# A graph network's contraction over two units and 256 columns at once

**Profiler page.** One profiled execution on the slowest core, in us unless ns is written; L12 is line 12 of the kernel. 1 busy time (PEld: TensorE's weight loads), 2 busy tenths in 40 slices (PEclk: granted clock), 3 DMA queues, 4 the chain that ended last, 5 costly groups with the idle time before them and its releaser, 6 DMA issues.

```text
span 2467.0 us, 93157 instructions
## 1 busy us (share of the span) xinstructions
PE 2436.7 (99%) x33472; PEld 2391.4 (97%) x33472; DVE 2363.9 (96%) x8910; ACT 2323.6 (94%) x5761; POOL 789.7 (32%) x2058
## 2 busy tenths in 40 slices
PE   7999999999999999999999999999999999999997
PEld 6999999999999999999999999999999999999997
DVE  7999999999999999999999999999999999999996
ACT  7999999999999999999999999999999999999996
POOL 2233333332333333323333333233333332333332
PEclk9999999999999999999999999999999999999999
DMA  0000000000000000000000000000000000000000
GB/s 24 6 9 4 9 9 4 9 7 6 9 4 9 9 4 9 8 5 9 4 9 9 4 9 8 5 9 4 9 9 4 9 8 5 9 4 9 9 1 5
DMA packets 38467, 17.64 MB, mean 7 GB/s; under 512 B 4528, under 2 KB 38448, under 8 KB 38448
## 3 DMA queue, kind: packets, MB, share of 16 engines
q1 hardware_dynamic: 37584, 17.06, 2.4%
q10 hardware_dynamic: 864, 0.33, 0.1%
HBM read 13.18 MB, written 4.19 MB: 7 GB/s over the span
## 4 chain that ended last, share of the span: by engine, by line
PE 98%; ACT 1%; issue 0%; DVE 0%; POOL 0%; DMA 0%; SPq 0%; POOLq 0%; DVEq 0%
PE ring L670 74%; PE contr L686 20%; PE contr L695 1%; PE misc L715 1%; PE misc L716 1%; PE misc L707 1%; PE misc L703 1%; ACT a L568 0%; ACT h L559 0%; PE misc L711 0%; DMA betar<-in_beta 0%; SPq L233 0%; DVE h L397 0%; DVE st L405 0%; POOL l0rs L269 0%
## 5 line engine op out<-in xcount | busy, mean ns | idle before, releaser
L670 PE MATMUL ring<-w2m,h 128*128 128x128 f32 x16384 | 1897.8, 276 | 2.4 <-DVE h L397 2.4
L670 PEld LDWEIGHTS ring<-w2m,h 128*128 128x128 f32 x16384 | 1862.5, 192 | 16.0 <-issue 15.8
L405 DVE BATCH_NORM_STATS2 st<-a 128x6 f32<-128x256 f32 x4096 | 1436.1, 410 | 75.2 <-ACT a L568 63.6
L559 ACT ACTIVATE h<-uv 128x128 f32<-128x128 f32 x4096 | 1313.2, 411 | 0.1
L568 ACT ACTIVATE a<-ring 128x1024 f32<-128x1024 f32 x1024 | 1141.4, 1115 | 111.1 <-PE ring L670 111.1
L397 DVE TENSOR_SCALAR h<-uv 128x128 f32<-128x128 f32 x4096 | 953.6, 289 | 2.7 <-ACT uv L576 2.7
L686 PE MATMUL contr<-a,z 128*32 128x128 f32 x16384 | 501.7, 278 | 6.7 <-POOL z L305 6.7
L686 PEld LDWEIGHTS contr<-a,z 128*32 128x32 f32 x16384 | 465.1, 108 | 23.1 <-POOL z L305 6.9
L289 POOL TENSOR_TENSOR nw<-y,var 128x64 f32<-128x64 f32 x128 | 46.0, 360 | 824.1 <-ACT y L594 824.1
L278 POOL TENSOR_SCALAR sq<-st,b2len,sums 128x64 f32<-128x64 f32 x128 | 92.2, 721 | 244.7 <-DVE st L405 244.7
L328 POOL TENSOR_SCALAR eprs<-epmv 128x1 f32<-128x1 f32 x64 | 18.8, 294 | 246.4 <-DVE epmv L451 246.4
(11 more groups left out here) (63 smaller groups left out, 847.8 us busy)
## 6 DMA issues: line engine op xcount, KB each, us to landing
nodes<-in_x SPq DMA_DIRECT2D x64, 64.0 KB, 1.7
adjn<-in_adj SPq DMA_DIRECT2D x64, 64.0 KB, 1.9
adjt<-in_adj_t SPq DMA_DIRECT2D x64, 64.0 KB, 1.8
out<-adjn SPq DMA_DIRECT2D x64, 64.0 KB, 1.6
ident<-in_ident ACTq DMA_DIRECT2D x1, 64.0 KB, 2.1
w0t<-in_w_t ACTq DMA_DIRECT2D x1, 64.0 KB, 2.3
b0r<-in_b ACTq DMA_DIRECT2D x1, 64.0 KB, 2.9
w2raw<-in_w SPq DMA_DIRECT2D x1, 64.0 KB, 2.8
```

The lines of the kernel that those rows point to most:

```text
L405: last = ve.bn_stats(st[:, n0:n0 + 2, :].rearrange("p e c -> p (e c)"), a[:, g, 2 * b * HID:2 * b * HID + 2 * HID])
L559: last = ac.activation(h[:, p % HRING, half * UNITS + e, :], uv[:, late, 1, :], ACT.Relu, bias=uv[:, late, 0, i:i + 1])
L670: last = pe.matmul(ring[:, 2 * TURN[p] + half, HID * e:HID * (e + 1)], h[:, p % HRING, half * UNITS + e, :], w2m[:, :], start=True, stop=True)
```

**Timings so far.**

- time, median of 3: 2469.62 us (2468.88 to 2470.0)
- the profiled execution: its own time: 2469.01 us
- its span: 2467.0 us
- granted TensorE clock: 0.998
- TensorE (PE) busy: 2436.7 us, 99%
- VectorE (DVE) busy: 2363.9 us, 96%
- ScalarE (ACT) busy: 2323.6 us, 94%
- GpSimd (POOL) busy: 789.7 us, 32%
- chain that ended last: PE 98%: products L670 74%, contraction L686 20%, b2 L695 1%

**Task.**

```python
hi = einsum('bsh,hk->bsk', x, W1[:H])
hj = einsum('bsh,hk->bsk', x, W1[H:])
h = relu(hi[:, :, None, :] + hj[:, None, :, :] + b1)
y = einsum('bijk,kl->bijl', h, W2) + b2
y = _layernorm(y, gamma, beta)
out = einsum('bij,bijh->bih', adj, y)
x = _layernorm(x + out)
```

**Modification.** A matmul of the contraction now takes two units' weight columns as its stationary side, in the same window of 32, and both units' rows of `a`, 256 columns, as its moving side. Each output row of `contr` then holds 256 columns, and only 128 of them belong to that row's unit: the first 128 for even nodes, the others for odd ones. VectorE picks them with two masked reads (`pick_even`, `pick_odd`) into `acc`; the second also leaves the row sum, for which there was a reduction before, and `scale_gamma` reads `acc` in SBUF. b2 is added in four column tiles of 32 rows and 256 columns. `z` is half as large, and GpSimd writes it by pairs of columns. TensorE's next graph waits for `acc_sum` rather than for `ep_gamma`.

```diff
     TILT = 1.0 / 8.0
     ZW = 32
-    ZP = ZW - 1
+    ZP = ZW - 2
     EPS = 1e-5
     PE_SUPPORT = 3
...
         b0r = sb("b0r", [N, F])
         b2raw = sb("b2raw", [N, HID])
         b2c = sb("b2c", [N, HID])
+        b2two = sb("b2two", [N, 2, HID])
+        parity = sb("parity", [N, 2])
+        acc = sb("acc", [N, 2, HID])
         gammar = sb("gammar", [N, HID])
         betar = sb("betar", [N, HID])
         neghalf = sb("neghalf", [N, 1])
...
         lnv = sb("lnv", [N, HALFN])
         y0 = sb("y0", [N, HALFN])
         nw = sb("nw", [N, 4, HALFN])
-        z = sb("z", [N, ZP + ZW * N])
+        z = sb("z", [N, ZP + ZW * (N // 2)])
         wn = sb("wn", [N, COLG, GROUPS // COLG, UNITS])
         accsum = sb("accsum", [N, 2])
         ep = sb("ep", [N, 4, HID])
...
         uv_late = sem("uv_late")
         summed = sem("summed")
+        picking = sem("picking")
         acc_sum = sem("acc_sum")
         acc_mean = sem("acc_mean")
         ep_beta = sem("ep_beta")
...
                                  y0[:, :].rearrange("p (c q e) -> p q c e", q=COLG, e=UNITS), ALU.mult).then_inc(nw_w, 1)
                 gp.wait_ge(nw_w, k)
                 gp.wait_ge(nw_c, k)
-                z_v = z[:, ZW * half * HALFN:ZW * (half + 1) * HALFN].rearrange("p (u r) -> p u r", r=ZW)[:, :, ZP:ZW]
-                gp.tensor_tensor(z_v, nw[:, 3, :].unsqueeze(2), nw[:, 2, :].unsqueeze(2), ALU.mult).then_inc(w_ready, 1)
+                z_v = z[:, ZW * half * HALFN // 2:ZW * (half + 1) * HALFN // 2].rearrange("p (u r) -> p u r", r=ZW)[:, :, ZP:ZW]
+                gp.tensor_tensor(z_v, nw[:, 3, :].rearrange("p (u r) -> p u r", r=2), nw[:, 2, :].rearrange("p (u r) -> p u r", r=2), ALU.mult).then_inc(w_ready, 1)
             def weights_by_node(s, half):
                 C = HALF // COLG
...
                 ve.wait_ge(l0_rstd, s)
                 ve.tensor_scalar(x1s[:, :], l0[:, 1, :], l0mv[:, 0:1], l0rs[:, 1:2], ALU.subtract, ALU.mult).then_inc(x1_ready, 1)
-            def sum_row(s):
+            def pick_even(s):
                 ve.wait_ge(summed, s)
-                ve.reduce_sum(accsum[:, 0:1], contr[:, 0:HID], mybir.AxisListType.X).then_inc(acc_sum, 1)
+                ve.tensor_scalar(acc[:, 0, :], contr[:, 0:HID], parity[:, 0:1], None, ALU.mult).then_inc(picking, 1)
+
+            def pick_odd(s):
+                ve.wait_ge(picking, s)
+                ve.scalar_tensor_tensor(acc[:, 1, :], contr[:, HID:2 * HID], parity[:, 1:2], acc[:, 0, :], ALU.mult, ALU.add,
+                                        accum_out=accsum[:, 0:1]).then_inc(acc_sum, 1)
             def level(s):
                 ve.wait_ge(acc_sum, s)
...
             def scale_gamma(s):
                 ve.wait_ge(acc_mean, s)
-                ve.scalar_tensor_tensor(ep[:, 1, :], contr[:, 0:HID], accsum[:, 1:2], gammar[:, :], ALU.add, ALU.mult).then_inc(ep_gamma, 1)
+                ve.scalar_tensor_tensor(ep[:, 1, :], acc[:, 1, :], accsum[:, 1:2], gammar[:, :], ALU.add, ALU.mult).then_inc(ep_gamma, 1)
             def end_stats(s):
                 ve.wait_ge(ep_sum, s)
...
                     for part in range(4):
                         if p > 0 or not first:
                             take_stats(done, part)
-                        if p == 11 and part == 1 and not first:
-                            sum_row(s - 1)
+                        if p == 11 and part == 0 and not first:
+                            pick_even(s - 1)
+                        if p == 11 and part == 2 and not first:
+                            pick_odd(s - 1)
                 if last:
                     end_stats(s - 1)
                     end_aggr(s - 1)
...
             ve.wait_ge(w2s, 5)
             ve.tensor_scalar(w2m[:, :], w2c[:, :], w2tilt[:, :], None, ALU.add).then_inc(w2s, 1)
+            ve.tensor_tensor(parity[:, :], diag4[:, 0:2], diag4[:, 2:4], ALU.add).then_inc(b2s, 1)
+            for e in range(2):
+                ve.tensor_scalar(b2two[:, e, :], b2raw[:, :], sums[:, 1:2], None, ALU.add).then_inc(b2s, 1)
             ve.wait_ge(consts_l0, N_CONST_L0)
             scale_linear(1)
             residual(1, 1)
...
             ve.wait_ge(a_moved, BATCH * PAIRS)
             for part in range(4):
                 take_stats(PAIRS - 1, part)
-            sum_row(BATCH)
+            pick_even(BATCH)
+            pick_odd(BATCH)
             level(BATCH)
             scale_gamma(BATCH)
             end_stats(BATCH)
...
             def contract_half(s, half):
                 if half == 0:
-                    after_earlier(pe, ep_gamma, s - 1)
+                    after_earlier(pe, acc_sum, s - 1)
                 pe.wait_ge(w_ready, half_no(s, half))
                 pe.wait_ge(a_moved, (s - 1) * PAIRS + (half + 1) * HALFP)
                 for step in range(half * HSTEPS, (half + 1) * HSTEPS):
-                    for e in range(UNITS):
+                    for b in range(2):
                         for q in range(COLG):
                             g = COLG * step + q
-                            at = ZP + ZW * (UNITS * g + e) - (UNITS * step + e)
-                            last = pe.matmul(contr[32 * q:32 * q + 32, 0:HID], z[:, at:at + ZW],
-                                             a[:, g, :].rearrange("p (b w e) -> p b e w", b=2, e=2)[:, e // 2, e % 2, :],
-                                             start=(step == 0 and e == 0), stop=False)
+                            at = ZP + ZW * (2 * g + b) - (UNITS * step + 2 * b)
+                            last = pe.matmul(contr[32 * q:32 * q + 32, 0:2 * HID].rearrange("p (e w) -> p e w", e=2), z[:, at:at + ZW],
+                                             a[:, g, :].rearrange("p (b w e) -> p b e w", b=2, e=2)[:, b, :, :],
+                                             start=(step == 0 and b == 0), stop=False)
                 last.then_inc(contracted, 1)
             def add_b2(s):
                 pe.wait_ge(wn_ready, half_no(s, 1))
-                pe.wait_ge(b2s, 2)
-                pe.matmul(contr[:, 0:HID], wn[:, :, :, :].rearrange("p q c e -> p (q c e)"), b2c[:, :], start=False, stop=True).then_inc(summed, 1)
+                pe.wait_ge(b2s, 8)
+                for q in range(COLG):
+                    last = pe.matmul(contr[32 * q:32 * q + 32, 0:2 * HID], wn[:, q, :, :].rearrange("p c e -> p (c e)"), b2two[:, :, :].rearrange("p e w -> p (e w)"),
+                                     start=False, stop=True)
+                last.then_inc(summed, 1)
             def support(s):
                 pe.wait_ge(xs_ready, s)
```

**Forecast.** The prediction took TensorE to bound the kernel, with the contraction bound by streaming columns. It summed 2469.6 - 12 (TensorE's saving) + 3 (stalls on late h) to about 2461 us, with a range of 2449 to 2474 us.

**After the run.** About level: a run takes 0.3% more time than it did.

The changed kernel takes 2476.48 us (median of 7 runs, 2476.2 to 2478.5) against 2469.62 us (the median of 7 runs too): 6.9 us more, a ratio of 1.003 with a 95% interval of 1.0021 to 1.0039. It is slower, by a small but measurable amount. The granted clock is 0.998 in both.

What follows compares the result with a forecast made beforehand.

Steps and rivals of the forecast that it cites:

- 12 us saved on TensorE: On TensorE, the contraction's halved per-record surcharge saves about 0.19 us per graph, 12 us in all, with b2 even.
- 3 us lost to stalls behind VectorE: An allowance of 3 us for TensorE stalling on late h, as VectorE's load grows.
- the one that called b2 even: Adding b2: four column tiles of 256 columns stream about 0.44 us, against 0.42 us before, half of it draining.
- The saving in the contraction: In the contraction, 32 records per group and half become 16, saving about 0.1 us per half, 0.2 us per graph.
- a surcharge per record halved: In the contraction's matmul records: about 12 cycles (5 to 6 ns) each beyond two cycles a column; only this is halved.
- VectorE's extra read would go into its slack: VectorE gains 0.42 us per graph, 27 us in all; most should vanish in its 63.6 us wait for ScalarE.
- The stated way to the other side: Waits for ScalarE do not shrink, VectorE sets the pace, half its extra 27 us shows: about 2480 us; slower: chance 0.20.

**Why the prediction was wrong.**

It forecast 2461 us, faster by 9 us, within 2449 to 2474 us: 12 us saved on TensorE (about 0.1 us in each half of the contraction, with b2 even) and 3 us lost to stalls behind VectorE. The kernel took 2476.48 us, 6.9 us more than before.

**The main cause: b2 streams twice the columns.** Once the accumulator holds 256 columns, b2 has to be added to all of them. Leaving b2 out saved 13.5 us in the old kernel and 27.0 us in the new one, so the change made b2 13.5 us dearer. With its column tiles kept but only 128 of the 256 columns filled (b2 is then missing for the odd nodes), the new kernel took 2464.93 us, 11.6 us less. So the columns alone carry all but some 2 us of the 13.5 us, and the unchanged kernel itself measured 2469.24 us beside the one run and 2470.24 us beside the other. The dearer b2 outweighs the 6.3 us by which the new kernel without b2 (2449.43 us) beats the old one without b2 (2455.7 us).

**The step that failed** is the one that called b2 even: "Four column tiles of 256 columns should stream about 0.44 us together, with no change of shape before them: even." The columns had been counted rightly, about 0.44 us against 0.22 us; the trace has 0.43 us. The mistake was to set the doubled streaming off against a drain, the price of changing the array's shape, of 0.20 us that was said to fall away. In the old order the contraction in column tiles was followed by b2 over the whole array, and the switch showed in b2's 0.42 us. In the new order b2 stays in column tiles, and the switch comes one step later, in the 32 products behind it: 3.77 us in place of 3.57 us. The sum of both went from 3.99 to 4.20 us a graph, 13.4 us in 64 graphs. The trace of the old kernel showed this beforehand: behind half 0, where no b2 comes between, 80 products take 9.13 us, while 80 at 3.57/32 us take 8.93 us. The Trainium skill (TensorEngine Tiling (Array Packing), Key Properties) states that a change of the tiling mode, other than a change of tile, drains the engine. The traces agree, with 0.20 us behind the column tiles in every kernel traced. Two runs show that this price is only moved by the form of b2. In the old kernel, b2 in four tiles of 128 columns took 2469.92 us against 2469.24 us; in the new one, b2 over the whole array took 2477.1 us against 2476.48 us.

**The saving in the contraction** was right in kind, too large in size. The prediction held the contraction to be bound by streaming, with only a surcharge per record halved, and had 0.1 us a half for it, 12 us in all; 6.3 us were measured for the rest of the change, 0.05 us a half. The pace behaved as forecast or a little better: records start 28.5 ns apart before and 55.1 ns after in half 0, which is 114 and 220 ns per record in each of the four column groups, for 128 and 256 columns, and would save (2 x 114 - 220) x 16 = 0.13 us. What was left out is the end: the four groups start one record's spacing apart, so the last one lags by 3 x 28.5 = 86 ns before and 3 x 55.1 = 165 ns after, and the switch waits for it. 0.13 - 0.08 = 0.05 us fits the measured size. This reading comes from the starts of the records alone; no run isolates it. The Trainium skill (TensorE: Matmul & The Clock Gate, Back-to-back issue gap) gives, for a matmul by itself, 134 cycles for 128 columns and 262 for 256, a fixed surcharge of 6. The products' 111.7 ns here are 268 cycles at 2.4 GHz (granted clock 1.00), twice its 134, which would fit two passes of the columns per record, each with its surcharge; no run tests that.

**VectorE's extra read would go into its slack**: right. Its part of the change alone, put into the old kernel, gave 2470.12 us against 2469.24 us (ratio 1.0001, 0.9992 to 1.0011). It worked 19 us more, where 27 us had been forecast, and its waits for ScalarE fell from 63.6 to 43.0 us. The 3 us allowed for stalls were not there beyond the noise of 1 us. The stated way to the other side, VectorE setting the pace at about 2480 us (half of the 27 us would give 2483 us), did not happen: the kernel got slower by another route.

Of the 15.5 us between forecast and measurement, b2 makes about 12, the contraction's smaller saving about 6.5, and the stalls that did not come take 3 off. The two measured terms in place of the forecast ones give 2469.6 - 6.3 + 13.5 = 2476.8 us; that sum has to close, since both terms are differences of the same four times. The independent account is that of the records' starts: 120 ns more a graph, 7.7 us in all, against 6.9 us.

**What to carry to other kernels.**

Where a matmul is bound by streaming, count streamed columns and not instructions. Computing two units against both units' columns and discarding half streams just what it did, and every other matmul into the same accumulator (a bias above all) grows with its width. When a cost seems to vanish because a change of array shape no longer stands before an operation, look at what comes behind: the shape must still change back, and the trace of before can have a place where one can read the price alone, as here behind half 0.

**What the runs showed of the hardware.**

The return from column tiles to the whole array costs 0.20 us whether b2 comes before or behind it. In the records' starts it has two parts: the first matmul over the whole array starts about 205 ns after the last tile's record of 128 columns (308 to 317 ns after one of 256), and the second one 213 ns after the first where 112 ns are the rule. The way in has a gap as well, the same before and after the change: the first record in column tiles starts 205 ns after the last one over the whole array.

The contraction's weight loads were halved (busy 465 us before, 256 us after), and all of the change but b2, these loads included, gained 6.3 us. Loads that run beside streaming columns are not worth their busy time.

VectorE can be busy for 97% of the span without setting the pace. In the changed kernel without b2 it was busy 2383.1 us of 2447.3 us and still waited 23.9 us for ScalarE, while TensorE was busy for 99%, and the kernel was 6.3 us faster than the old one without b2.
